# Attention with a routed expert layer on one core: a new order of steps, packed constant loads, selectors staged at once

### Which function is being tuned?

```python
def xattn(x, cond, q_w, q_b, kv_w, kv_b, proj_w, proj_b):   # x is layernorm(x)
    q = (x @ q_w + q_b).reshape(B, N, H, hd).transpose(0, 2, 1, 3)
    kv = (cond @ kv_w + kv_b).reshape(B, condN, 2, H, hd)
    k, v = kv[:, :, 0].transpose(0, 2, 1, 3), kv[:, :, 1].transpose(0, 2, 1, 3)
    attn = softmax(einsum('bhnd,bhmd->bhnm', q * hd ** -0.5, k))
    out = einsum('bhnm,bhmd->bhnd', attn, v)
    return out.transpose(0, 2, 1, 3).reshape(B, N, C) @ proj_w + proj_b

def ffn(x, gamma, beta, router_w, W1, W2):
    xn = (x - mu) * rsqrt(var + 1e-5) * gamma + beta
    probs = softmax(einsum('btd,ed->bte', xn, router_w) / 1.5)
    w, idx = top_k(probs, 2)
    wdense = sum(one_hot(idx, 8) * w[..., None], axis=-2)
    h = silu(einsum('btd,edf->betf', xn, W1))            # 8 experts, 128 -> 512
    y = einsum('betf,efd->betd', h, W2)                  # 512 -> 128
    return einsum('bte,betd->btd', wdense, y) + x

x = x + xattn(layernorm(x), ctx, ...)
x = x + ffn(layernorm(x), ...)
```

### What was edited?

All times of the list are new, and a pair with an even number has other times than one with an odd number. In units of the list, a pair went from KD at -6.7 to PR at 26.2 and goes from KD at 7.9 (even) or 4.3 (odd) to PR at 64.3 or 66.0; a chunk's scatters began at 66.0 and begin at 135.1. The last PR, after which the expert steps come, was at 336.2 and is at 376.0. The small loads are packed into four tensors on the host, each with a semaphore of its own; the four groups of selectors are loaded at once into four tiles (two of xr, two of x1) and copied by ScalarE ahead of its first step; VectorE's start no longer waits for the constants, and the first product of the router's sums is made in LT of chunk 0; the second clearing of kd stands ahead of the list; the token and pair constants are loaded in LX of chunk 2, and the spare rows in XS of chunk 0. SyncE's wait for the token load ahead of the list is gone.

```diff
@@ -27,19 +27,23 @@
 SCALE = float(HD) ** -0.5
 EPS = 1e-5
 TEMP = 1.5
-N_LDW, N_LDV, N_CV = 6 * 16, 13 * 16, 21
+N_LDV, N_CV = 16, 21
 ONE_EPS, EPS_EPS = 1.0 + EPS, EPS * EPS
 
 PERIOD = 10.0
-PAIR = dict(KD=-6.694, SC00=-1.342, SC01=0.953, SC10=2.794, SC11=4.894, MT=6.843, ND=7.500, ST00=10.494, EX00=10.544, ST01=12.046,
-            EX01=12.714, ST10=13.726, EX10=13.776, ST11=15.168, EX11=15.954, PV=18.892, OE=19.384, OT=21.259, ON=24.460, PR=26.246)
-CHUNK = dict(LX=-71.094, A0=-37.125, CT=-36.320, A1=-32.605, A2=-32.555, XH=-32.008, XP=-30.446, XT=-28.842, QP=-22.040, KP=-21.275,
-             QL=-20.108, KL=-18.952, KG0=-14.102, QG0=-12.582, QG1=-12.010, KG1=-11.559, KG2=-11.147, KG3=-10.803, QG2=-7.132,
-             QG3=-4.471, VP=3.685, B0=36.892, B1=37.204, B2=40.072, B3=40.122, XR=45.536, XS=47.646, ZT=48.719, RT=50.779,
-             LT=50.829, LS=50.879, LE=50.929, TP0=51.516, TP1=54.578, TP2=54.628, TP3=54.678, TP4=54.728, TP5=54.778, TP6=54.828,
-             TP7=56.287, TP8=58.612, TP9=59.378, TP10=60.094, TP11=61.382, TP12=61.726, RK=64.779, TP13=64.943, TP14=65.280,
-             TP15=66.502, TP16=66.552)
-SCATTER, SCATTER_GAP, LAYER = 66.0, 2.0, 0.8
+PAIR = (dict(KD=7.918, SC00=14.244, SC01=14.913, SC10=16.538, SC11=19.107, MT=22.522, ND=24.478, ST00=24.933, EX00=25.649,
+             ST01=27.129, EX01=27.348, ST10=31.862, EX10=31.912, ST11=34.098, EX11=34.148, PV=40.417, OE=40.517, OT=44.454,
+             ON=55.277, PR=64.271),
+        dict(KD=4.325, SC00=12.151, SC01=14.280, SC10=15.710, SC11=17.762, MT=20.724, ND=22.698, ST00=24.381, EX00=25.168,
+             ST01=26.246, EX01=27.351, ST10=28.568, EX10=28.618, ST11=32.998, EX11=34.196, PV=40.220, OE=40.270, OT=44.342,
+             ON=47.450, PR=65.998))
+CHUNK = dict(LX=-42.394, A0=-33.959, A1=-29.067, A2=-29.017, XH=-28.042, CT=-22.327, XP=-16.375, XT=-13.778, KP=-4.801, KL=-4.261,
+             QP=-2.005, QL=-0.524, KG0=2.959, KG1=3.507, KG2=3.706, KG3=4.463, QG0=6.788, QG1=7.908, QG2=12.483, QG3=12.533,
+             VP=13.311, B0=79.087, B1=84.045, B2=90.531, XR=111.429, B3=115.070, ZT=119.428, RT=124.468, LT=124.518, LS=124.568,
+             LE=126.172, TP0=127.975, TP1=130.603, TP2=132.959, TP3=133.009, TP4=133.059, TP5=133.109, TP6=133.159, TP7=133.209,
+             TP8=133.259, TP9=134.100, TP10=136.554, TP11=136.604, TP12=136.654, RK=140.166, TP13=140.267, TP14=140.317,
+             TP15=140.367, TP16=140.417, XS=143.779)
+SCATTER, SCATTER_GAP, LAYER = 135.114, 2.0, 0.8
 
 
...
@@ -77,9 +81,9 @@
             return (stem, n, int(digits[0]), int(digits[1]))
         return (name, n) if stem in ("A", "B") else (stem, n, int(digits)) if digits else (name, n)
 
-    timed = [(PERIOD * p + t, named(name, p)) for p in range(NP) for name, t in PAIR.items()]
+    timed = [(PERIOD * p + t, named(name, p)) for p in range(NP) for name, t in PAIR[p % 2].items()]
     timed += [(2 * PERIOD * c + t, named(name, c)) for c in range(NC) for name, t in CHUNK.items()]
-    end = PERIOD * (NP - 1) + PAIR["PR"]
+    end = PERIOD * (NP - 1) + PAIR[(NP - 1) % 2]["PR"]
     for c in range(NC):
         t = 2 * PERIOD * c
...
@@ -205,20 +209,17 @@
         res = nc.dram_tensor("res", (NB, S, D), F, kind="Internal").ap()
 
         xn = tile(st, "xn", [128, TC], F, 2)
-        tri = tile(st, "tri", [128, 128])
         ones = tile(st, "ones", [128, 128])
-        tri24 = tile(st, "tri24", [128, 24, 24])
-        places = tile(st, "places", [128, 9])
-        p512, eoff = places[:, 0:1], places[:, 1:9]
-        eo2 = tile(st, "eo2", [128, 25])
+        consts = tile(st, "consts", [128, 770])
+        tri, tri24 = consts[:, 0:128], consts[:, 128:704].rearrange("p (a b) -> p a b", a=24)
+        p512, eoff, eo2 = consts[:, 704:705], consts[:, 705:713], consts[:, 713:738]
+        iot = consts[:, 738:770].rearrange("p (i e) -> p i e", e=8)
         tokf = tile(st, "tokf", [128, 4], F, 2)
         dst = tile(st, "dst", [128, 4, 8])
         ws = tile(st, "ws", [128, 4, 512], R)
-        idf = tile(st, "idf", [128, 128])
+        wa = tile(st, "wa", [128, 272])
+        idf, qwf, rwf, cols = wa[:, 0:128], wa[:, 128:256], wa[:, 256:264], wa[:, 264:272]
         selr = tile(st, "selr", [128, 16, 128], R)
-        rwf = tile(st, "rwf", [128, 8])
-        cols = tile(st, "cols", [128, 8])
-        iot = tile(st, "iot", [128, 4, 8])
         nhalf = tile(st, "nhalf", [128, 2, 4])
         xh = tile(st, "xh", [128, 4, 128], F, 2)
...
@@ -265,15 +266,14 @@
         offi = tile(st, "offi", [128, NBLK], U32)
         ebi = tile(st, "ebi", [128, NBLK], U32)
         xb0 = tile(st, "xb0", [128, 4, ROW])
-        stg = xr
+
+        stg = xr[0], xr[1], x1[0], x1[1]
 
         sa = ExitStack()
-        qwf = tile(sa, "qwf", [128, 128])
-        kwf = tile(sa, "kwf", [CD, 128])
-        vwf = tile(sa, "vwf", [CD, 128])
-        pwf = tile(sa, "pwf", [128, 128])
-        vbb = tile(sa, "vbb", [CS, 128])
-        pbb = tile(sa, "pbb", [128, 128])
+        kvw = tile(sa, "kvw", [CD, 256])
+        kwf, vwf = kvw[:, 0:128], kvw[:, 128:256]
+        wb = tile(sa, "wb", [128, 384])
+        pwf, pbb, vbb = wb[:, 0:128], wb[:, 128:256], wb[0:CS, 256:384]
         xin = tile(sa, "xin", [128, 4, 128], F, NX)
         cin = tile(sa, "cin", [CS, 4, CD], F, 3)
...
@@ -369,15 +369,10 @@
                     w.wait_ge("cT", c - 2)
                 if c >= 1:
                     c_load(c)
-
-            def sel_load(g):
-                w.wait_ge("c_sel", g - 1)
-                load(stg[g % 2][:, :, :], sel[:, 4 * g - 8:4 * g - 4, :], f"ld_sel{g % 2}")
-
-            def XT(c):
-                if c == 0:
-                    sel_load(2)
-                    sel_load(3)
+                if c == 2:
+                    load(tokf[0][:, :], tok, "ld_t")
+                    load(pair[0][:, 1, :], cst[:, 770:786], "ld_p")
+                    load(pair[1][:, 1, :], cst[:, 770:795], "ld_p")
 
             def KD(p):
...
@@ -399,6 +394,8 @@
             def XS(c):
                 w.wait_ge("xr", 4 * c + 4)
                 load(res[4 * c:4 * c + 4].rearrange("b n d -> n b d"), xr[c % 2][:, :, :], f"sx{c % 2}")
+                if c == 0:
+                    load(xs[E * AREA:, :].rearrange("(p q) w -> p (q w)", q=4), spare[BLK:, :].rearrange("(p q) w -> p (q w)", q=4), "pads")
 
             def WL(e_):
...
@@ -466,22 +463,14 @@
                 load(y1[k][:, :], lines(ys[NB * S:2 * NB * S], c), f"cb{k}")
 
             x_load(0)
-            load(idf[:, :], ident, "ld_id")
+            load(wa[:, :], wa_in, "ld_a")
             c_load(0)
-            for dst, src in ((qwf[:, :], qw), (kwf[:, :], kw), (rwf[:, :], rwT), (cols[:, 0:1], qb),
-                             (cols[:, 1:2], kb), (cols[:, 4:5], one24)):
-                load(dst, src, "ld_w")
-            for g in range(2):
-                load(stg[g][:, :, :], sel[:, 8 + 4 * g:12 + 4 * g, :], f"ld_sel{g}")
-            for dst, src in ((vwf[:, :], vw), (pwf[:, :], pw), (vbb[:, :], vb), (pbb[:, :], pb), (cols[:, 2:3], gam),
-                             (cols[:, 3:4], bet), (iot[:, :, :], iota), (tri[:, :], cst[:, 0:128]),
-                             (flat(tri24), cst[:, 128:704]), (places[:, :], cst[:, 704:713]),
-                             (eo2[:, :], cst[:, 713:738]), (pair[0][:, 1, :], cst[:, 738:754]), (pair[1][:, 1, :], cst[:, 738:763])):
-                load(dst, src, "ld_v")
-            load(tokf[0][:, :], tok, "ld_t")
-            load(xs[E * AREA:, :].rearrange("(p q) w -> p (q w)", q=4), spare[BLK:, :].rearrange("(p q) w -> p (q w)", q=4), "pads")
-            w.wait_ge("ld_t", 16)
-            stages = {"LX": LX, "XT": XT, "KD": KD, "ND": ND, "XS": XS, "WL": WL, "WS": WS, "PD": PD, "BX": BX, "BW1": BW1, "BW2": BW2, "RL": RL, "YL": YL}
+            load(kvw[:, :], kvw_in, "ld_kv")
+            for g in range(4):
+                load(stg[g][:, :, :], sel[:, (4 * g + 8) % 16:(4 * g + 8) % 16 + 4, :], f"ld_sel{g}")
+            load(wb[:, :], wb_in, "ld_b")
+            load(consts[:, :], cst[:, 0:770], "ld_v")
+            stages = {"LX": LX, "KD": KD, "ND": ND, "XS": XS, "WL": WL, "WS": WS, "PD": PD, "BX": BX, "BW1": BW1, "BW2": BW2, "RL": RL, "YL": YL}
             for name, *at in order:
                 if name in stages:
...
@@ -523,7 +511,7 @@
                 ins.then_inc(sems["cT"], 1)
 
             def KP(c):
-                w.wait_ge("ld_w", N_LDW)
+                w.wait_ge("ld_kv", 16)
                 w.wait_ge(*freed("CT", c))
                 t, s, n = bank("KP", c)
                 w.wait_ge(s, n)
@@ -546,7 +534,7 @@
                 eng.matmul(t[:, 0:KC], selr[:, 12 + g, :], kl[:, :], start=False, stop=True).then_inc(sems["kc"], 1)
 
             def VP(c):
-                w.wait_ge("ld_v", N_LDV)
+                w.wait_ge("ld_kv", 16)
                 w.wait_ge(*freed("CT", c))
                 t, s, n = bank("VP", c)
...
@@ -612,6 +600,7 @@
                 ins.then_inc(sems["onT"], 1)
 
```

(52 more changed lines are left out.)

### Where does the old version spend its time?

One profiled execution on the slowest core, in us unless ns is written; L12 is line 12 of the kernel. 1 busy time (PEld: TensorE's weight loads), 2 busy tenths in 40 slices (PEclk: granted clock), 3 DMA queues, 4 the chain that ended last, 5 costly groups with the idle time before them and its releaser, 6 DMA issues.

```text
span 795.9 us, 16854 instructions
## 1 busy us (share of the span) xinstructions
PE 675.2 (85%) x5772; PEld 527.3 (66%) x5772; DVE 504.4 (63%) x1591; ACT 484.6 (61%) x843; POOL 458.8 (58%) x626
## 2 busy tenths in 40 slices
PE   0699998889889898889988996999989989999940
PEld 0476776677677576667766764777868768877730
DVE  2256676566556556666666525787767778888943
ACT  1467775677466456666665534868766667777820
POOL 3111465677556645766673561756766776667670
PEclk9889998999679689998998856999999999999975
DMA  6423341524224142433122135689869768789936
GB/s 192 106 69 93 83 141 41 165 70 142 51 69 139 51 145 63 131 83 105 43 53 56 48 108 186 206 289 356 296 213 310 246 185 267 255 307 356 353 117 204
DMA packets 107868, 127.20 MB, mean 160 GB/s; under 512 B 41755, under 2 KB 64168, under 8 KB 107624
## 3 DMA queue, kind: packets, MB, share of 16 engines
q1 hardware_dynamic: 96392, 102.26, 41.1%
q0 software_dynamic: 9088, 19.68, 7.1%
q10 hardware_dynamic: 2304, 4.20, 1.4%
HBM read 81.56 MB, written 40.86 MB: 154 GB/s over the span
## 4 chain that ended last, share of the span: by engine, by line
PE 70%; ACT 9%; issue 6%; DMA 4%; SPq 3%; another core or an unknown queue 3%; POOL 3%; DVE 2%; POOLq 0%; ACTq 0%; DVEq 0%
PE po L594 8%; PE pt L581 7%; PE ps L565 5%; ACT P L777 4%; PE pm L514 3%; PE pm L537 3%; PE pt L496 2%; SPq L355 2%; PE pm L665 2%; PE pt L498 2%; PE pt L497 2%; PE pm L554 2%; PE pm L538 2%; PE pm L688 2%
## 5 line engine op out<-in xcount | busy, mean ns | idle before, releaser
L1272 POOL DMA_INDIRECT xs<-zz,idx x128 | 133.2, 1041 | 146.0 <-issue 57.2
L1279 POOL DMA_INDIRECT ys<-yo,to x156 | 168.0, 1077 | 75.0 <-issue 42.8
L777 ACT ACTIVATE P<-pt 77x1024 f32<-77x1024 f32 x128 | 130.6, 1020 | 29.4 <-PE pt L581 21.0
L899 DVE TENSOR_REDUCE mx<-ps 128x8 f32<-128x616 f32 x128 | 102.0, 797 | 68.1 <-PE ps L565 64.6
L1146 DVE TENSOR_TENSOR sl<-sf,sh 128x512 fp32r<-128x512 f32 x156 | 107.2, 691 | 49.6 <-ACT sh L823 22.5
L581 PE MATMUL pt<-qc,kc 32*77 32x128 f32 x1024 | 69.6, 258 | 21.3 <-ACT P L777 15.8
L565 PE MATMUL ps<-kd,qc 128*128 128x308 f32 x256 | 82.4, 407 | 5.3 <-DMA kd<-kc 3.5
L581 PEld LDWEIGHTS pt<-qc,kc 32*77 32x77 f32 x1024 | 50.3, 158 | 53.7 <-ACT P L777 29.4
L821 ACT ACTIVATE sf<-pt 128x512 f32<-128x512 f32 x78 | 47.1, 604 | 50.8 <-PE pt L498 34.3
L594 PE MATMUL po<-P,v 77*18 77x128 f32 x2048 | 72.5, 291 | 3.3 <-issue 3.0
L594 PEld LDWEIGHTS po<-P,v 77*18 77x18 f32 x2048 | 58.0, 104 | 18.9 <-issue 15.7
(11 more groups left out here) (209 smaller groups left out, 1703.2 us busy)
## 6 DMA issues: line engine op xcount, KB each, us to landing
ws<-wsd SPq DMA_DIRECT2D x26, 512.0 KB
w1o<-wsd SPq DMA_DIRECT2D x26, 512.0 KB
w2o<-wsd SPq DMA_DIRECT2D x26, 512.0 KB
xb<-xs SPq DMA_DIRECT2D x39, 288.0 KB
wsd<-ws SPq DMA_DIRECT2D x8, 1024.0 KB
y<-ys SPq DMA_DIRECT2D x32, 256.0 KB
kd<-kc SPq DMA_DIRECT2D x128, 57.8 KB
xin<-in_x SPq DMA_DIRECT2D x16, 256.0 KB, 4.2
```

Of the source, the lines that this page charges most:

```text
L777: eng.activation(P[(2 * p + i) % 4][:, two, :, :], pT[0:CS, :, :].rearrange("m j (g n) -> m j g n", g=4), ACT.Exp, scale=SCALE).then_inc(s ...
L899: eng.tensor_reduce(mx[p % 2][:, :].rearrange("n (j i g) -> n g i j", j=4, i=2)[:, 2 * h:2 * h + 2, i, :], ps[:, :, 0:KC].rearrange("n g ( ...
L1272: eng.indirect_dma_start(out=xs, out_offset=at, in_=zz[b][:, j % 4, :], in_offset=None).then_inc(sems[f"sw{b}"], 16)
L1279: eng.indirect_dma_start(out=ys, out_offset=at, in_=yo[u % NYO][:, q, :], in_offset=None).then_inc(sems[f"ys{u % NYO}"], 16)
```

### What were the times without the change?

| what | value |
|---|---|
| device time, median of 3 (lowest to highest) | 814.64 us (790.54 to 816.68) |
| device time of the profiled execution | 797.76 us |
| its span from first to last instruction | 795.9 us |
| mean granted TensorE clock over the span | 0.892 |
| TensorE matmuls busy | 675.2 us (85%) |
| VectorE, ScalarE, GpSimd busy | 504.4, 484.6, 458.8 us |
| 100 to 440 us: TensorE busy, granted clock | 304.83 us, 0.88 |
| 200 to 300 us: TensorE busy, granted clock | 87.54 us, 0.76 |
| 465 to 490 us: TensorE busy, granted clock | 16.62 us, 0.50 |
| rank matmul (RK) before the scatter at 471.50 us | starts at 467.99 us |
| last projection (PR) starts, first block transpose (BT) starts | 483.92 us, 484.94 us |
| x chunk, issue to landing, median | 4.2 us |
| share of the chain that ended last | TensorE 70%, ScalarE 9%, issue 6%, DMA 4% |

### What did the forecast say?

The prediction took TensorE's queue, run in fixed list order, to bound the attention phase. It summed 814.6 - 7 - 12 + 10 + 3 to about 803 us and predicted 802 us, range 778 to 828.

### Faster or slower?

Slower: a run takes 6.5% more time than it did.

| | before | after |
|---|---|---|
| device time, median of 10 | 813.5 us (790.54 to 823.85) | 852.27 us (840.5 to 864.2) |
| ratio after to before, 95% interval | | 1.0653 [1.0533, 1.0774] |
| span of the profiled execution | 795.9 us | 844.8 us |
| mean granted TensorE clock of it | 0.892 | 0.848 |

The account below looks back on a forecast made before the run.

Parts of the forecast that it names:

- The start: Before attention: VectorE's statistics no longer stand behind thirteen small constant loads, TensorE's 12.49 us wait leaves the path; -7 us.
- The attention phase: TensorE's waits for exponentials (10.2 us) and ScalarE's evictions (9.7 us) halve through wider spacing, scaled to the phase; -12 us.
- The passage: From attention to experts: block 0 waits for chunk 11's later scatters, a 21 us chain about half hidden; +10 us.
- 3 more for the clock: In the passage: the low clock that follows an idle TensorE adds perhaps 3 us.
- the last projections hide about half: In the passage: the last projections cover about half of the 21 us chain to block 0, leaving +10 us.
- The late steps: Router steps and scatters of a chunk, taken as standing about 65 units later, 3.3 chunks.
- The strongest way to the other side: Attention phase wins nothing as TensorE's work fills it; passage idles the full 21 us at low clock; about 827 us.

### Why was the prediction wrong?

It said 802 us, 778 to 828, and 852.27 us was measured, on the other side of 813.5 us and outside the range. (Its own terms, 814.6 - 7 - 12 + 10 + 3, add up to 808.6 and not to the 803 that it wrote; that slip is small beside the miss.)

The main cause is the new list of times, and not the loads: with the old times and the new loads the kernel took 808.15 us. The traces show two parts of it.

The first part is depth. The projection of a pair stands 38 to 40 units of the list later than before, the second normalisation, router and scatters of a chunk 42 to 78, and what had been done beside the attention work of later chunks is now done behind it. That adds 25.6 us between the last scores and the first expert block, called the passage here (45.4 us to the last projection instead of 28.3, and then 9.5 us to the first block instead of 1.0), and 22.2 us on expert blocks 0 to 13 (112.7 us instead of 90.5). The first five chunks, whose late steps are put off, took 19.3 us less (103.7 instead of 123.0); if all of that is put down to the depth too, 28.5 us are left. That depth costs time was shown in the kernel before: with the projections and all behind them one chunk period later it took 827.5 us against 803.84; of the 30.4 us by which its profiled span was longer than that of the kernel before, 16.6 are the passage, 11.1 the attention phase and 2.2 expert blocks 0 to 13. With the chunk steps alone one period later its profiled span was 25.4 us longer, 11.4 of them in blocks 0 to 13, 10.8 in the later blocks and 0.2 in the passage.

The second part is the new order within a chunk's period: with all steps running, nine chunks took 278.2 us instead of 254.9, 23.3 us more. The deeper lists in the old order had 261.3 and 263.8 us there, and every kernel with the new times 278.2 or more. The 11.8 us by which the first score matmul comes earlier are lost again in blocks 13 to 38 (11.6 us).

- **The start was to give 7 us.** The path was named rightly: the first score matmul came 11.8 us earlier, and putting the selector copies first in ScalarE's queue cost nothing visible, all four being done at 9.9 us, when the first transposes ran. A gain of the whole kernel is not shown: with the old times and the new loads the medians differ by 9 us (808.15 against 817.02), but the ranges overlap, and in its profiled execution the attention phase took 10.7 us more and gave the start back.
- **The attention phase was to give 12 us, half of TensorE's waits.** This step failed. First to last score matmul went from 419.7 to 421.9 us. The waits for the exponentials were to shrink, since more work stands between one score transpose and the next; they grew from 10.2 to 35.7 us between 100 and 440 us, and the wait ahead of the q projection (9.7 us for the eviction, 6.1 without a name) went. With all steps running there is a gap of about 4 us in every chunk, where before most were about 2 us, and the clock is at 0.78 instead of 0.87. Spacing on one engine was read off the list and taken for the gain; the cyclic order across engines was not followed. How sharp that order is, a run of the kernel before showed in which only the scatters stood 5 units earlier: 843.63 against 809.01 us, all of it in this phase, since the scatters held the normalised input of the next chunk back in GpSimd's queue.
- **The passage was to cost 10 us, and 3 more for the clock.** The mechanism named, block 0 waiting for chunk 11's scatters, is there: 8.4 us. It was not the larger part. That the last projection itself stands 40 units later was on the list, and the prediction used the projections as cover ("the last projections hide about half"); in fact that move is the 17.1 us. The step that failed is that subtraction: the work that moves behind the last scores was counted as hiding a wait, not as time. The late steps were also taken as 65 units later, where the scatters moved by 69 and most of the router by 73 to 78. The clock was at half through all of the passage, but so it was in the shorter one before, so no trace shows a fall of the clock that would be worth the 3 us.
- **The expert phase was left out of the sum.** Blocks 0 to 13, with what is left of chunks 12 to 15 among them, took 22.2 us more; TensorE was busy for 9.1 us more of it and stood for the rest. The waits are on the rows: 4.30 us for zz, the second normalisation's result, at 538.57 us, 3.21 us ahead of the second table of blocks at 606.46 us, 4.33 us for the load of block 13 at 613.53 us, each more than TensorE waited at once in that stretch before.
- **The strongest way to the other side, 827 us with nothing won in the attention phase and 21 us idle in the passage,** had the right signs and still missed by 25 us: it too had no term for the expert blocks, and none for slower chunks.

Left open. In the changed kernel neither part was undone. With the second half of a chunk one period earlier it took 847.31 us, 5 us under the 852.27 us of another chip and not the 22 that the depth had promised: the wait for chunk 11's scatters went, but blocks 0 to 13 still took 112.3 us and the attention phase took 439.2. So the 22.2 us on those blocks are not a matter of depth alone, and depth does not simply add to the new cyclic order. Putting the scatters of the changed kernel behind their indices made it slower (864.04 us).

What holds TensorE for 4 us in every chunk of it is not settled either: its rows name ScalarE, and ScalarE's name nothing. The traces point at the burst of scatters. In the six kernels where GpSimd issues four or more in a row in the attention phase, ScalarE has 6 to 10 such unnamed waits of over 2.2 us between 100 and 440 us; in the three where it issues at most three in a row it has none. In those three TensorE waited 16.7 to 43.2 us between 140 and 440 us for tiles that GpSimd normalises instead, so no run shows what the burst alone costs.

Blocks 13 to 38 took 11.6 us more, most of it in three single blocks that took 4 to 6 us longer than the 6.4 us of the others, where before had two such of about 4. TensorE's waits without a named releaser grew there from 6.8 to 11.4 us, and 2.5 us of waiting for VectorE are new; what causes them is not shown.

### What carries over to other kernels?

When a software pipeline is made deeper, count the drain: the work that moves behind the last chunk is done at the end with little beside it, and here at the low clock too; 20 units more cost 24 us although no instruction was added. A phase that runs faster at first (here 103.7 us instead of 123.0 for five chunks) may only have put its later stages off, so compare stretches in which all stages run. And before a step is moved in a shared order, look at the engine that issues it: what waits at the head of an in-order queue holds back all behind it, and half a pair's distance for the scatters was worth 35 us by the medians.

### What did the runs show of the hardware?

- A repeated gap and the clock go together. In the changed kernel the granted clock went to half once a chunk from 168 us on, nine times out of ten within a gap of TensorE, and seven chunks in a row took 30.4 to 31.0 us each; the old order took 25.0 to 34.2 us.
- A matmul's row can run ahead of what takes up its result by 4 us, with nothing else named that was waited for: ScalarE and VectorE took up at 354.50 and 354.54 us what rows of TensorE show done at 349.9 and 350.4.
- Eight scatters back to back, from 486.31 to 496.26 us, hold GpSimd for 10 us: a row of about 1 us and 0.3 us of idle time each.
- Bursts of scatters and stops of the other engines come together. In the changed kernel, with up to six scatters in a row in a chunk, ScalarE stopped 9 times for 37.8 us in all between 140 and 440 us without a named releaser; with the scatters behind their indices, at most two in a row, it never did.
